# First layer of a two-layer network: one weight piece per output tile is turned before that tile's low words are made, its sums spread over four banks, left-over down weights loaded ahead of x

### What is the reference?

```python
x  = x + _L0_ffn_ref(_L0_cond_ref(x, L0_cond_weights, itok_B_0_15), ...)
x  = x + _L1_ffn_ref(_L1_cond_ref(x, ..., itok_B_2_6, 0), L1_ffn_weight, L1_ffn_bias)

def _L0_cond_ref(x, weights, condition):        # one 64 x 64 matrix per batch entry
    return jnp.einsum('bct,bcd->bdt', x, weights[condition])

def _L0_ffn_ref(...):                           # the "first layer"
    base = jnp.einsum('bsd,od->bso', x, W_base) + b_base
    ...                                         # plus a low-rank term through a Fourier basis
    return base + update * SCALING

def _L1_cond_ref(...):                          # F = 2752, H = 1024, rank 16, adapter per batch entry
    gate = lora_add(jnp.einsum('bnh,fh->bnf', x, W_gate), x, A_gate, B_gate)
    up = lora_add(jnp.einsum('bnh,fh->bnf', x, W_up), x, A_up, B_up)
    act = jax.nn.silu(gate) * up
    return lora_add(jnp.einsum('bnf,hf->bnh', act, W_down), act, A_down, B_down)

def _L1_ffn_ref(x, weight, bias):
    return jnp.einsum('bsi,oi->bso', x, jnp.sign(weight)) + bias
```

### What does the change do?

In the first layer of each group the pieces that the next stage needs are spread differently. Beside the output tiles 0, 1 and 2 go the three pieces of B, beside 3 the adapter AG, beside 4 AU, beside 5 REM, beside 6 G0; each is turned before the tile's `made_unit` or `first_weight_unit` on DVE and given its low words after `x1_low`. Before, group 0 had AG at tile 4, the three of B at 5, AU at 6, REM at 7 and G0 after them, and the later groups had AG at 2, B at 3 and 4, AU at 5, REM at 6 and G0 after the loop. On ACT, the unit's high word is copied before `x1_tile`. The tiles' sums go to four banks besides 6 and 7 in the later groups (three in group 0), and PE waits for the last user of the bank rather than for the tile two before. The left-over columns of W_down are loaded before the seventh sign part and the next group's x, and in the last part of a group two thirds of down tile 4 are multiplied earlier.

```diff
--- before.py
+++ after.py
@@ -64,7 +64,7 @@
 
 
 
-HEAD = (["AG"] * 2 + ["B"] * 3 + ["AU"] * 2 + ["REM"] * 2 + ["G0"] * 2 + ["BREM"] + ["U0"] * 2
+HEAD = (["B"] * 3 + ["AG"] * 2 + ["AU"] * 2 + ["REM"] * 2 + ["G0"] * 2 + ["BREM"] + ["U0"] * 2
         + ["G1"] * 2 + ["ADREM"])
 PART = (["U1"] * 2 + ["D0"] * 2 + ["G2"] * 2 + ["D1"] * 2 + ["U2"] * 2 + ["D2"] * 2 + ["AD"] + ["nextG0"] * 2
         + ["Sq"] * 2 + ["nextB"] * 3 + ["nextU0"] * 2 + ["nextG1"] * 2)
@@ -93,7 +93,10 @@
 CONSTS = 4
 S1_BANKS = ((0, 2), (2, 4), (4, 6))
 OUT_BANKS = (0, 1, 2, 6, 7, 3, 4, 5)
-X1_BANKS = (6, 7, 0, 1, 0, 1, 0, 1)
+
+X1_BANKS = {True: (6, 7, 0, 1, 0, 1, 2, 0), False: (6, 7, 0, 1, 2, 3, 0, 1)}
+
+BESIDE = {0: ("B", 0), 1: ("B", 1), 2: ("B", 2), 3: ("AG", 0), 4: ("AU", 1), 5: ("REM", None), 6: ("G0", None)}
 WEIGHT_BANKS = 2
 RANK_BANKS = 2
 
@@ -384,6 +387,7 @@
                 load_sign_part(g, 6)
                 for k in range(3, 6):
                     load_gate_up(g, NQ - 1, NAT_GU + k, NQ - 1, k)
+                load_down_rest(g)
                 load_sign_part(g, 7)
 
             sp.dma_start(act_f[:, 0:P], identity).then_inc(ident_in, 16)
@@ -415,7 +419,6 @@
                 group(g)
                 for p in range(3):
                     load_x(g + 1, p, g)
-                load_down_rest(g)
                 load_x(g + 1, 3, g)
                 load_weight(g + 1, 0)
                 load_weight(g + 1, 1)
@@ -423,7 +426,6 @@
                 for u in range(2, KC):
                     load_weight(g + 1, u)
             group(NG - 1)
-            load_down_rest(NG - 1)
             store(NG - 1)
             for s in range(2):
                 sp.wait_ge(out_stored[s], 64 * (START + NG))
@@ -761,29 +763,31 @@
 
             def first_layer_all(g, making):
 
+                act.wait_ge(out_psum, START + 8 * g)
                 for u in range(KC):
-                    x1_tile(g, u)
-                    if making and u in (0, 1, 3, 4):
-                        store_weight(u + 4 - u // 3)
                     if u < 5:
                         if making:
                             made_unit(3 + u)
                         else:
                             weight_unit(g, 3 + u)
-                    if making and u == 4:
-                        act.wait_ge(plain_lo, 12)
-                        for v in range(KC):
-                            act.wait_ge(w_stored[v], 16)
-                    if u == (4 if making else 2):
-                        act.wait_ge(out_psum, START + 8 * g)
-                        adapter_unit(g, "AG", 0)
-                    for j in {5: (0, 1, 2)} .get(u, ()) if making else {3: (0, 1), 4: (2,)}.get(u, ()):
-                        lora_b_tiles(g, 0, "B", 0, (j,))
-                    if u == (6 if making else 5):
-                        adapter_unit(g, "AU", 1)
-                    if u == (7 if making else 6):
-                        unit(g, 0, "REM", SPLIT_REM)
-                unit(g, 0, "G0", SPLIT_GU)
+                    x1_tile(g, u)
+                    if making and u in (0, 1, 3, 4):
+                        store_weight(u + 4 - u // 3)
+                    name, n = BESIDE.get(u, (None, None))
+                    if name == "B":
+                        lora_b_tiles(g, 0, "B", 0, (n,))
+                    elif n is not None:
+                        if making and name == "AG":
+                            act.wait_ge(plain_lo, 8)
+                            for v in range(4):
+                                act.wait_ge(w_stored[v], 16)
+                        adapter_unit(g, name, n)
+                    elif name is not None:
+                        unit(g, 0, name, {"REM": SPLIT_REM, "G0": SPLIT_GU}[name])
+                if making:
+                    act.wait_ge(plain_lo, 12)
+                    for v in range(4, KC):
+                        act.wait_ge(w_stored[v], 16)
                 c = first_of("BREM")
                 doubled(g, 0, c, [rest_columns(kind) for kind in range(2)],
                         bank_of(c)[:, 0:P].rearrange("p (t f) -> p t f", t=2))
@@ -872,18 +876,24 @@
                     cols = slice(512 * half, 512 * half + 512)
                     piece_low(g, q, c + half, split[:, s, 1, cols], bank_of(c + half), split[:, s, 0, cols])
 
+            def weight_turn(g, q, name, n):
+
+                dve.wait_ge(nat_full[nat_slot(g, n)], nat_filled(g, q, n))
+                turn_unit(g, q, first_of(name), nat[:, nat_slot(g, n), :])
+
             def weight_unit(g, q, name, n, m):
 
-                dve.wait_ge(nat_full[nat_slot(g, n)], nat_filled(g, q, n))
+                weight_turn(g, q, name, n)
+                unit_lows(g, q, first_of(name), m)
+
+            def adapter_turn(g, name, n):
+
+                dve.wait_ge(nat_a_full[n], 128 * ((2, 1)[n] * g + 1))
+                turn_unit(g, 0, first_of(name), nat_a[:, n].rearrange("p b c -> p (b c)"))
+
+            def adapter_lows(g, name, n):
+
                 c = first_of(name)
-                turn_unit(g, q, c, nat[:, nat_slot(g, n), :])
-                unit_lows(g, q, c, m)
-
-            def adapter_unit(g, name, n):
-
-                dve.wait_ge(nat_a_full[n], 128 * ((2, 1)[n] * g + 1))
-                c = first_of(name)
-                turn_unit(g, 0, c, nat_a[:, n].rearrange("p b c -> p (b c)"))
                 for half in range(2):
                     ks = slice(4 * half, 4 * half + 4)
                     piece_low(g, 0, c + half, pairs[:, ks, :, 2 + n, :],
@@ -998,7 +1008,7 @@
             def x1_total(g, u):
                 dve.wait_ge(x1_psum, 8 * g + u + 1)
                 dve.wait_ge(xt_copied, 8 * g + 8)
-                dve.scalar_tensor_tensor(out=acc[:, u, :], in0=ps[:, X1_BANKS[u], :], scalar=b_col[:, u:u + 1],
+                dve.scalar_tensor_tensor(out=acc[:, u, :], in0=ps[:, X1_BANKS[g == 0][u], :], scalar=b_col[:, u:u + 1],
                                          in1=acc[:, u, :], op0=ALU.add, op1=ALU.add).then_inc(x1_sum, 1)
 
             def x1_low(g, u):
@@ -1258,33 +1268,37 @@
                     x1_total(g, u)
                     if making and u in (0, 1, 3, 4):
                         add_weight(u + 4 - u // 3)
+                    beside_turn(g, u)
                     if u < 5:
                         if making:
                             made_unit(3 + u)
                         else:
                             first_weight_unit(g, 3 + u)
-                    if u < 7:
-                        first_layer_piece(g, u, making)
-                        x1_low(g, u)
-                x1_low(g, KC - 1)
-                if making:
-                    first_layer_piece(g, KC - 1, making)
-                weight_unit(g, 0, "G0", NAT_GU, SPLIT_GU)
+                    x1_low(g, u)
+                    beside_lows(g, u)
                 lora_b_rest(g)
 
-            def first_layer_piece(g, u, making):
-
-                if u == (4 if making else 2):
-                    dve.wait_ge(x1_sum, 8 * g + 2)
-                    adapter_unit(g, "AG", 0)
-                for j in {5: (0, 1, 2)} .get(u, ()) if making else {3: (0, 1), 4: (2,)}.get(u, ()):
+            def beside_turn(g, u):
+
+                name, n = BESIDE.get(u, (None, None))
+                if name == "B":
+                    dve.wait_ge(x1_sum, 8 * g + u + 1)
                     dve.wait_ge(nat_b_full, 256 * (NQ * g + 1))
-                    lora_b_turn(g, 0, "B", j)
-                    lora_b_low(g, 0, "B", j)
-                if u == (6 if making else 5):
-                    adapter_unit(g, "AU", 1)
-                if u == (7 if making else 6):
-                    weight_unit(g, 0, "REM", NAT_REM, SPLIT_REM)
+                    lora_b_turn(g, 0, "B", n)
+                elif n is not None:
+                    adapter_turn(g, name, n)
+                elif name is not None:
+                    weight_turn(g, 0, name, {"REM": NAT_REM, "G0": NAT_GU}[name])
+
+            def beside_lows(g, u):
+
+                name, n = BESIDE.get(u, (None, None))
+                if name == "B":
+                    lora_b_low(g, 0, "B", n)
+                elif n is not None:
+                    adapter_lows(g, name, n)
+                elif name is not None:
+                    unit_lows(g, 0, first_of(name), {"REM": SPLIT_REM, "G0": SPLIT_GU}[name])
 
             def group(g, last):
                 ranks(g)
@@ -1369,14 +1383,18 @@
                 pe.wait_ge(plain_lo, 12 * g + 4 + u + 1)
                 if half == 0:
                     pe.wait_ge(mixed_lo, 8 * g + 4)
-                if u >= 4:
-                    pe.wait_ge(x1_sum, 8 * g + u - 1)
+                if g == 0 and u == 6:
+                    pe.wait_ge(w_added, KC)
+                else:
+                    user = max((v + 1 for v in range(u) if X1_BANKS[g == 0][v] == X1_BANKS[g == 0][u]), default=0)
+                    if user:
+                        pe.wait_ge(x1_sum, 8 * g + user)
```

(23 more changed lines are left out.)

### What does the profiler show before the change?

How to read it: one execution, slowest core, us unless ns; L and a number is a source line. 1 busy time by engine, 2 the same in 40 slices (tenths; PEclk the granted TensorE clock), 3 DMA queues, 4 the chain that set the end, 5 groups by cost and what they waited for, 6 DMA issues and landing times.

```text
span 1994.5 us, 31433 instructions
## 1 busy us (share of the span) xinstructions
PE 1930.7 (97%) x9072; PEld 1611.3 (81%) x9072; DVE 1496.7 (75%) x2482; ACT 764.5 (38%) x1450; POOL 542.7 (27%) x933
## 2 busy tenths in 40 slices
PE   6899999999989999999998999999999899999998
PEld 5688888887878888888797888888878788888876
DVE  6787777777767777877776877777866787777785
ACT  3343333333344333333334443333324443334331
POOL 6332222212414222221421422222071222222000
PEclk9999999999999999999999999999999999999999
DMA  9545555542556544444445655455235555555411
GB/s 245 139 105 112 108 117 117 111 97 77 125 127 124 111 102 105 104 102 85 115 111 125 128 118 106 104 114 108 73 81 132 119 121 116 113 111 117 99 32 43
DMA packets 320565, 219.43 MB, mean 110 GB/s; under 512 B 177128, under 2 KB 311144, under 8 KB 320480
## 3 DMA queue, kind: packets, MB, share of 16 engines
q1 hardware_dynamic: 282976, 190.00, 41.6%
q0 software_dynamic: 36352, 24.19, 7.2%
q10 hardware_dynamic: 1152, 4.19, 0.6%
HBM read 205.40 MB, written 12.58 MB: 109 GB/s over the span
## 4 chain that ended last, share of the span: by engine, by line
PE 77%; DVE 11%; ACT 5%; issue 5%; DMA 1%; SPq 1%; POOLq 0%; ACTq 0%; DVEq 0%; POOL 0%
PE ps L1337 21%; PE ps L1339 21%; PE ps L1338 21%; PE ps L1536 6%; DVE ps L850 3%; DVE split L836 2%; PE ps L1464 2%; PE ps L1387 2%; PE ps L1388 2%; DVE acc L1001 1%; ACT split L564 1%; PE ps L1363 1%; ACT lora_b L564 1%; SPq L357 1%; DVE hidden L836 1%
## 5 line engine op out<-in xcount | busy, mean ns | idle before, releaser
L1337 PE MATMUL ps<-x,split 128*128 128x512 f32 x1376 | 540.9, 393 | 7.5 <-DVE split L836 7.2
L1339 PE MATMUL ps<-x,split 128*128 128x512 f32 x1376 | 537.8, 391 | 0.0
L1338 PE MATMUL ps<-x,split 128*128 128x512 f32 x1376 | 537.3, 390 | 0.0
L589 ACT ACTIVATE split<-ps 128x512 fp32r<-128x512 f32 x344 | 203.0, 599 | 458.3 <-DVE ps L850 445.9
L488 POOL DMA_DIRECT2D nat_ad<-L_cond_A_down x224 | 137.3, 620 | 789.3 <-DVE ps L850 780.2
L1337 PEld LDWEIGHTS ps<-x,split 128*128 128x128 f32 x1376 | 260.0, 189 | 58.8 <-DVE split L836 10.9
L1339 PEld LDWEIGHTS ps<-x,split 128*128 128x128 f32 x1376 | 259.5, 189 | 56.4
L1338 PEld LDWEIGHTS ps<-x,split 128*128 128x128 f32 x1376 | 259.7, 189 | 54.8
L1337 PE MATMUL ps<-hidden 128*128 128x512 f32 x672 | 262.0, 390 | 0.0
L1338 PE MATMUL ps<-hidden 128*128 128x512 f32 x672 | 261.6, 389 | 0.0
L1339 PE MATMUL ps<-hidden 128*128 128x512 f32 x672 | 261.4, 389 | 0.0
(11 more groups left out here) (127 smaller groups left out, 2768.9 us busy)
## 6 DMA issues: line engine op xcount, KB each, us to landing
nat<-L_cond_W_gate SPq DMA_DIRECT2D x336, 128.0 KB
nat<-L_cond_W_up SPq DMA_DIRECT2D x336, 128.0 KB
nat_down<-L_cond_W_down SPq DMA_DIRECT2D x112, 384.0 KB, 6.4
nat_a<-L_ffn_weight SPq DMA_DIRECT2D x128, 128.0 KB, 2.7
nat<-effective_weight SPq DMA_DIRECT2D x24, 512.0 KB
nat<-x SPq DMA_DIRECT2D x16, 512.0 KB
nat_b<-L_cond_B_gate POOLq DMA_DIRECT2D x224, 24.0 KB, 2.2
nat_b<-L_cond_B_up POOLq DMA_DIRECT2D x224, 24.0 KB, 2.2
```

Of the source, the lines that this page charges most:

```text
L589: act.activation(dst, src, func).then_inc(piece_hi, 1)
L1337: pe.matmul(dst, a[0], b[0], start=first, stop=False)
L1338: pe.matmul(dst, a[0], b[1], start=False, stop=False)
L1339: return pe.matmul(dst, a[1], b[0], start=False, stop=last)
```

### How fast was the old version?

| what | value |
|---|---|
| measured, median of three runs | 1998.65 us (1998.65 to 2000.5) |
| profiled execution, its own time | 1996.23 us |
| its span in the profile | 1994.5 us |
| TensorE busy (PE) | 1930.7 us, 97% |
| VectorE busy (DVE) | 1496.7 us, 75% |
| ScalarE busy (ACT) | 764.5 us, 38% |
| granted TensorE clock, mean | 0.991 |
| DVE, one piece of 512 columns turned (L850) | mean 701 ns |
| DVE, low word of one such piece (L836) | mean 686 ns |
| DVE, low word of one unit of 1024 columns (L836, from 81.06 us) | 1.23 us |
| DVE, one sum of a first-layer tile (L1001, from 86.27 us) | 0.74 us |

### What was expected?

TensorE, busy 97% of the span, was taken as the bound, so only its idle time counted. The terms 15 + 8 + 2 - 3 gave a 22 us gain: 1976.5 us predicted, range 1967 to 1989.

### What happened to the run time?

The changed kernel took 1947.41 us, median of four runs (1946.61 to 1948.94), against 1999.43 us for the kernel before beside it.

The account below looks back on a forecast made before the run.

Parts of the forecast that it names:

- First step: First layer of later groups: four banks remove two bank waits, 3.3 us a group, within about 15 us in three groups.
- Second step: Group 0's first layer: without the long stop PE's clock falls less, about 0.28 of 8.3 busy us, or 2 us.
- Third step: Last part of each group: earlier left-over load and moved down tile, at most 1 us a group; none or one counted.
- Fourth step: First layer, tiles 3 to 6: a tile costs DVE 5.5 us against PE's 5.4, so 3 us off for new waits.
- the 7 or 8 us that were allowed: Group 0's first layer: AU at tile 4 gives back 7 or 8 us of 11.3 us of PE waits.
- The strongest way to the other side: All 32 tiles: early turn delays the weight's low words, 7 us a tile not 5.4; about 2010 us; slower 0.07.

### Why the prediction missed the size

The prediction said that TensorE is the engine that sets the time, that the change takes idle time out of it in the first layer and at the start of the next stage, and that the kernel gets faster. That was right. It gave 1976.5 us, with 1967 to 1989 us as the range; measured were 1947.41 us against 1999.43 us before. Four steps failed, all to the same side: the gain was 52 us where 22 us were forecast.

**The main cause of the 52 us** is the new order of VectorE's work: one small piece or unit beside each output tile, from the first tile on, with ScalarE's copies largely covered by other work. With that order alone, and the old banks, loads and last part, the kernel took 1961.71 us (ratio 0.9822), 35 to 37 us less than the kernel before, and every stretch of the first layer was as short as with the whole change. Before, VectorE took 10.3 us for one step while TensorE made a tile in about 5.4 us, and 5.0 us of that step were idle waits for ScalarE. Of this gain, turning the piece ahead of the low words is worth about 10 us, all in group 0 (with the turn put behind them the span was 1956.6 us against 1946.4); in the later groups VectorE then stood 1.68 us at each piece of B and TensorE lost nothing, so there one piece per tile and ScalarE's new order were enough. G0 beside tile 6 is worth about 5.6 us over four groups (span 1952.0 us with G0 after the loop). How the rest divides between the spread of the pieces and ScalarE's new order (the weight's copy ahead of x1's) wasn't tried.

**First step: four banks take away the bank waits.** It read the stops of 3.3 us a group as a lack of banks. They were late sums: with the banks alone the kernel took 2001.15 us against 1998.6 us (ratio 1.001, 0.9995 to 1.0024), the bank stops were gone, and 2.2 us of new stops stood at the ranks, 2.0 us of them again ending with a sum. With the order alone and two banks no wait for a sum was left. The 10 us that the step counted did come, but by luck: the order brought them, not the banks.

**Second step: the clock, 2 us in group 0 and nothing elsewhere.** The term was mis-sized by far. TensorE's busy time fell by 13.7 us for the same matmuls, about 9 us of it by the clock and about 4 us because each of some 20 stops cost about 0.25 us more than its idle time (the next two matmuls start late). In group 0 the ranks, after a stop of 7.4 us, took 6.5 us instead of 4.0. In each later group there were three stops of 1.6 to 1.9 us within 20 us, and behind the last of them six to eight matmuls started 0.43 us apart instead of 0.23. The trace of the kernel before showed it: 363.4 us for the gate and up products of the later groups against 361.8 us in group 0. By the stages the clock was worth 2.5 us in group 0, as forecast, 1.6 us in each later group and 1.5 us in the last part of group 2.

**Third step: the last part is worth one microsecond at most.** It gave 11.6 us. TensorE had stops of 1.2, 1.8 and 2.4 us for the left-over products and four of 0.7 us for the down ranks, 8.3 us, and a slower clock behind the longest (granted 0.66 in the five microseconds after it). The prediction saw the wait for the left-over products only as a sum and did not ask what was behind it: VectorE idle for 11.3 us, up to 4.3 us at a time, for a load of the left-over down weights that was issued late and behind three loads of x. With the load moved alone the kernel took 1988.55 us (ratio 0.9951), and the stretch from the last gate and up product to the sign layer fell from 27.5, 28.0 and 30.2 us to 26.0 to 26.2 us. The moved down tile alone gained nothing (ratio 1.0005); with the load moved too the stretch was 25.07 us, about 1 us less in each group. The two are worth more together than apart.

**Fourth step: a tile costs VectorE 5.5 us, as much as TensorE's 5.4, so 3 us go to new waits.** It added up lengths. In the trace of the kernel after, the five items take 4.9 us from the first start to the last end (545.18 to 550.06 us), as each starts a little before the one ahead of it ends, and VectorE has 0.57 us to spare at such a tile. No new wait appeared. In group 0 likewise all 11.3 us of stops went, not the 7 or 8 us that were allowed.

The sum: 3 us not spent, 3 us more in group 0, 8 us of stops in the last parts, and 12 us of busy time beyond the 2 us counted (7 us of clock, some 4 us around the stops) make the 26 us between the 22 us forecast and the 48 us by which the span fell.

The strongest way to the other side was a turn ahead of the low words that holds each tile up for 7 us. It was the reverse: that turn fills the wait for ScalarE, and with the turn put behind the low words group 0 takes 10 us more. The 2010 us given for it does not follow from its own figures either: 1.6 us at each of 32 tiles is 51 us, which less the 25 us gained would be about 2025 us.

### What carries over to other kernels?

A stop of the bounding engine on a buffer asks two questions: are there too few buffers, or does the engine that frees them come late? Look at when the freeing instruction could have run and when it did (here 6 us apart), and at what its engine waited for in between; more buffers only move a stop that lateness makes. Spread the small jobs evenly, one per step, put something between asking another engine for a word and using it, and price a stop with the slower clock that the trace shows behind it and the slow start after it, not by its idle time alone. A small load that something waits for goes ahead of the large ones.

### What was not expected of the hardware?

In the kernel before, each later group had stops of TensorE of about 1.74, 1.57 and 1.91 us within 20 us. The clock stayed at full speed behind the first two, and behind the last six to eight matmuls ran at half. So a stop can cost its own length or nearly twice that.

Neither the number of stops nor their length tells which. A row of stops is not needed: with the banks alone a single stop of 1.97 us ahead of the ranks was followed by a granted clock of 0.66 over the next five microseconds. A longer stop need not do it: at one and the same place in the last parts, the wait for the left-over pieces, a stop of 2.12 us with the order alone was followed by 0.66, and stops of 2.94 and 3.29 us with the banks alone and of 3.28 us with the down tile moved alone were followed by 1.00. After the first 60 us none of the stops of 1.0 to 1.8 us in the eight traces was followed by a lower clock. What decides it stays open.
